# Cross-attention and a per-unit FFN on one core: mask added on VectorE, row maximum subtracted on GpSimd, values built early, and separate orders for fill, loop and drain

### What is the reference?

```python
q = layernorm(x) @ Wq.T; k = ctx @ Wk.T; v = ctx @ Wv.T        # 16 heads of 32
logits = einsum('bhqd,bhkd->bhqk', q, k) / sqrt(32)
logits = where(mask == 0, -1e9, logits)
probs = softmax(logits)                                         # 77 keys in a row
x = x + einsum('bhqk,bhkd->bhqd', probs, v) @ Wo.T
s = layernorm(x) @ Win + bin                                    # 64 units
h = relu(s[..., None] * W1 + b1)                                # 16 inner values a unit
g = einsum('btmh,mh->btm', h, W2) + b2
x = x + g @ Wout + bout
```

### What does the change do?

1. **Mask.** The mask matmul is gone from `logits`. VectorE adds the mask while it reads the logits out of PSUM, into `probs`, and takes the maximum from there; GpSimd subtracts it. `logits` k waits for the addition of half k-2 alone.
2. **Values.** `wv` and `wo` are transposed and the values of all batches computed in step -2. Twelve DMAs place batch 0 in `v_now` (step -2), one copies it to the second buffer and twelve place batches 1 to 3 in `v_blocks` (step 0). In the loop a refill is one DMA of 128 rows of 3072 bytes. `h_normal` 0 of step 0 waits for `v_placed`, since `h_normed` and `h_parts` share memory with `v_all`. The sixteen DMAs of `wout` move into step 0, ahead of `turn_p`.
3. **Orders.** Each engine has three lists: fill (steps -2 to 0), loop (1 to 13) and drain (14 to 17).

```diff
+            def subtract(step, k):                      # GpSimd
+                pool.wait_ge(max_done, n + 1)
+                top = row_max[:, k, :, :].rearrange("p b h -> p (b h)").unsqueeze(2).broadcast_to([P, 2 * HC, KEYS])
+                pool.tensor_tensor(block_of(k), block_of(k), top, ALU.subtract).then_inc(shifted, 1)
...
             def maxima(step, k):                        # VectorE
                 dve.wait_ge(lg_ready, n + 1)
-                dve.tensor_reduce(top, logits, AX.X, ALU.max).then_inc(max_done, 1)
                 if not (isinstance(n, int) and n < 4):
                     dve.wait_ge(p_lowered, n - 3)
-                dve.wait_ge(max_done, n + 1)
-                dve.tensor_tensor(probs_of(k), logits, top.unsqueeze(3).broadcast_to([P, 2, HC, KEYS]), ALU.subtract)\
-                    .then_inc(shifted, 1)
+                dve.tensor_tensor(probs_of(k), logits, mask_bias[:, g.slot, k // 2, :].unsqueeze(1).unsqueeze(1)
+                                  .broadcast_to([P, 2, HC, KEYS]), ALU.add).then_inc(masked, 1)
+                dve.wait_ge(masked, n + 1)
+                dve.tensor_reduce(top, probs_of(k), AX.X, ALU.max).then_inc(max_done, 1)
...
             def logits(step, k):                        # TensorE
-                    pe.wait_ge(shifted, n - 1)
+                    pe.wait_ge(masked, n - 1)
...
-                    pe.matmul(bank.rearrange("p (h k) -> p h k", k=KEYS), ident16[:, :],
-                              mask_bias[:, g.slot, t, :].unsqueeze(1).broadcast_to([P, HC, KEYS]), start=True, stop=False)
                     for m, (qp, kp) in enumerate(((0, 0), (0, 1), (1, 0))):
                         last = pe.matmul(bank, qT[:, g.parity, qp, c, rows], k_blocks[:, buffer, kp, c, :],
-                                         start=False, stop=(m == 2))
+                                         start=(m == 0), stop=(m == 2))
...
+            def place_values(step):                     # SP, step -2
+                sp.wait_ge(pool_const, 15)
+                mm.wait_read(sp, step, "v", 0)
+                for i, (n, h, key, first, size) in enumerate(CUTS):
+                    sp.dma_start(v_now[first:first + size, 0, i, :], v_all[key:key + size, 0, h, :])\
+                        .then_inc(v_ready[0], 16)
+            def place_rest(step):                       # SP, step 0, after turn_p 3
...
+                sp.dma_start(v_now[:, 1, :, :].rearrange("p i n -> p (i n)"),
+                             v_now[:, 0, :, :].rearrange("p i n -> p (i n)")).then_inc(v_ready[1], 16)
...
+                for i, (n, h, key, first, size) in enumerate(CUTS):
+                    sp.dma_start(v_blocks[first:first + size, :, i, :], v_all[key:key + size, 1:B, h, :])\
+                        .then_inc(v_placed, 16)
             def next_values(step):                      # SP, in the loop
...
+                    sp.dma_start(v_now[:, buffer, :, :].rearrange("p i n -> p (i n)"),
+                                 v_blocks[:, batch - 1, :, :].rearrange("p i n -> p (i n)")).then_inc(v_ready[buffer], 16)
```

More of the change, by code:

```diff
@@ L68 @@
 ALL = (AHEAD, FRONT, SOFT, BACK, FFN)
+FILL, LOOP, DRAIN = "fill", "loop", "drain"
 FIRST_FULL = 2
@@ new lines, in place_wout, with fill_step @@
+            def place_wout(step):
+                if step.i != 0:
+                    return
+                sp.wait_ge(wout_high, 1)
+                sp.wait_ge(wout_low, 1)
+                for j in range(J):
+                    for part in range(2):
+                        sp.dma_start(wout[unit_rows(j, part), :], wout_parts[MJ * j:MJ * (j + 1), part, :])\
+                            .then_inc(wout_placed, 16)
+            def fill_step(step):
+                ahead, soft, late = (AHEAD in step.parts, SOFT in step.parts, LATE in step.parts)
+                if soft:
+                    place_wout(step)
+                    turn_p(step, 0)
+                    turn_p(step, 1)
+                    turn_p(step, 2)
+                    turn_p(step, 3)
+                    place_rest(step)
+                if late:
+                    place_values(step)
+                if ahead:
+                    turn_x(step, 0)
+                    turn_x(step, 1)
+                    turn_x(step, 2)
+                if soft:
+                    turn_h(step, 0)
+                    turn_h(step, 1)
+                if ahead:
+                    turn_x(step, 3)
+                if soft:
+                    next_values(step)
@@ L489, in one_step, with loop_step @@
+            def loop_step(step):
+                ahead, soft, back, ffn = (AHEAD in step.parts, SOFT in step.parts, BACK in step.parts, FFN in step.parts)
                 if back:
@@ L491, in one_step @@
                     turn_p(step, -3)
+                if ffn:
+                    store(step, 0)
+                if back:
                     turn_p(step, -2)
@@ L1119, in one_step @@
                 if soft:
[L1120 to L1129 removed]
+                    h_means(step, 0)
+                if front:
+                    q_low(step, 3)
+                if ffn:
+                    output(step, 3)
+            run(dve, fill_step, loop_step, drain_step)
         @block.tensor
```

849 lines of the change are left out of this document (646 added, 203 removed).

### What did one profiled run look like?

One profiled execution on the slowest core, in us unless ns is written; L12 is line 12 of the kernel. 1 busy time (PEld: TensorE's weight loads), 2 busy tenths in 40 slices (PEclk: granted clock), 3 DMA queues, 4 the chain that ended last, 5 costly groups with the idle time before them and its releaser, 6 DMA issues.

```text
span 979.1 us, 17043 instructions
## 1 busy us (share of the span) xinstructions
PE 799.1 (82%) x5778; PEld 382.9 (39%) x5778; DVE 660.0 (67%) x1199; ACT 536.4 (55%) x835; POOL 529.1 (54%) x499
## 2 busy tenths in 40 slices
PE   6257769897989799797989796988989798987745
PEld 5123334444444445252534343443535353533221
DVE  2145257876787778686878777676888687776632
ACT  2344245746666566657484757456665748363712
POOL 5124028664757565656575665556575657455520
PEclk9678979998999999899999999898999899998988
DMA  9513026483847567564858394655666585626231
GB/s 338 129 45 59 4 54 129 89 188 76 187 101 174 103 146 136 94 146 104 185 105 177 84 190 96 133 133 115 152 129 127 112 175 113 124 58 137 60 101 44
DMA packets 336084, 118.78 MB, mean 121 GB/s; under 512 B 324652, under 2 KB 325316, under 8 KB 335992
## 3 DMA queue, kind: packets, MB, share of 16 engines
q1 hardware_dynamic: 335415, 116.97, 54.7%
q10 hardware_dynamic: 576, 0.64, 0.2%
HBM read 22.64 MB, written 16.78 MB: 40 GB/s over the span
## 4 chain that ended last, share of the span: by engine, by line
PE 50%; DVE 10%; issue 10%; POOL 9%; SPq 8%; ACT 7%; DMA 5%; ACTq 0%; POOLq 0%; DVEq 0%
PE mm_banks L1189 12%; PE tr_banks L1189 10%; PE lg_banks L1226 5%; SPq L413 5%; PE mm_banks L1244 5%; PE mm_banks L1290 5%; POOL p_parts L609 4%; POOL probs L603 3%; PE mm_banks L1301 3%; ACT inner L781 2%; PE tr_banks L1281 2%; PE lg_banks L1223 2%; DVE probs L984 2%; DVE row_max L980 2%; PE mm_banks L1181 2%
## 5 line engine op out<-in xcount | busy, mean ns | idle before, releaser
L609 POOL TENSOR_TENSOR p_parts<-probs,p_parts 128x616 f16<-128x616 f32 x128 | 172.6, 1355 | 89.0 <-ACT p_parts L761 87.5
L1189 PE MATMUL tr_banks<-xT,wqT 128*128 128x512 f16 x768 | 179.2, 388 | 32.9 <-DMA xT<-x_parts 27.8
L603 POOL TENSOR_TENSOR probs<-probs,row_inv 128x616 f32<-128x616 f32 x128 | 154.3, 1216 | 66.9 <-DVE row_inv L1000 66.9
L1189 PE MATMUL mm_banks<-woT,aT 128*128 128x512 f16 x768 | 173.4, 383 | 10.4 <-DVE aT L1006 5.6
L1226 PE MATMUL lg_banks<-k_blocks,qT 128*128 128x308 f16 x768 | 151.0, 313 | 0.0
L753 ACT ACTIVATE probs<-probs 128x616 f32<-128x616 f32 x128 | 89.4, 710 | 72.3 <-DVE probs L984 71.7
L587 POOL TENSOR_TENSOR x_parts<-x_normed,x_parts 128x512 f16<-128x512 f32 x64 | 74.0, 1156 | 101.5 <-ACT x_parts L722 101.3
L1189 PEld LDWEIGHTS tr_banks<-xT,wqT 128*128 128x128 f16 x768 | 73.8, 99 | 135.3 <-issue 48.3
L984 DVE TENSOR_TENSOR probs<-lg_banks,row_max 128x616 f32<-128x616 f32 x128 | 102.4, 800 | 32.6 <-POOL p_parts L609 22.5
L761 ACT ACTIVATE p_parts<-probs 128x616 f16<-128x616 f32 x128 | 90.9, 710 | 49.7 <-POOL probs L603 45.6
L1189 PEld LDWEIGHTS mm_banks<-woT,aT 128*128 128x128 f16 x768 | 74.5, 98 | 103.8 <-issue 14.4
(11 more groups left out here) (93 smaller groups left out, 990.9 us busy)
## 6 DMA issues: line engine op xcount, KB each, us to landing
xr<-in_x SPq DMA_DIRECT2D x32, 512.0 KB, 5.7
out_x<-xr SPq DMA_DIRECT2D x32, 512.0 KB, 2.9
pT<-p_parts SPq DMA_TRANSPOSE x128, 3.6
k_blocks<-kT_all SPq DMA_DIRECT2D x32, 38.5 KB, 2.3
pT<-in_L_xattn_Wk SPq DMA_DIRECT2D x1, 1024.0 KB, 8.9
pT<-in_L_xattn_Wq SPq DMA_DIRECT2D x1, 1024.0 KB, 13.0
wv_raw<-in_L_xattn_Wv SPq DMA_DIRECT2D x1, 1024.0 KB, 15.2
hT<-in_L_xattn_Wo SPq DMA_DIRECT2D x1, 1024.0 KB, 16.5
```

Source lines behind the costliest of these rows:

```text
L603: pool.tensor_tensor(block_of(k), block_of(k), inv, ALU.mult).then_inc(probs_ready, 1)
L609: pool.tensor_tensor(p_parts[:, k % PS, 1, 0:2 * LW], probs[:, k % 4, :], p_parts[:, k % PS, 0, 0:2 * LW], ALU.subtract).then_inc(p_lowere ...
L1189: last = pe.matmul(bank, stationary(a, c), moving(b, c), start=(n == 0), stop=(n == len(passes) - 1))
```

### How fast was the old version?

| | us |
|---|---|
| median of 3 runs (lowest, highest) | 976.37 (975.87, 976.71) |
| the profiled execution | 980.87 |
| its span, first to last instruction | 979.1 |
| busy: PE, DVE, ACT, POOL | 799.1, 660.0, 536.4, 529.1 |
| granted TensorE clock, mean | 0.928 |

### What was predicted before the run?

TensorE led the chain, but a step was 16.5 of VectorE, GpSimd and ScalarE chain plus 33.4 of TensorE. Fill -17, loop -10, drain -6 sum to -33: 947.9 profiled, 943.5 median; range 928 to 958.

### Did it help?

Run time went down by 3.3%.

The changed kernel takes 943.25 us at the median (941.48 to 948.66) against 976.54 (975.87 to 976.93) for the kernel before on the same chip: a ratio of 0.967, 95% interval 0.963 to 0.971. The forecast was 943.5. Its profiled execution took 944.61, with a span of 942.9.

What follows compares the result with a forecast made beforehand.

Steps and rivals of the forecast that it cites:

- Loop, -10: Twelve loop steps: 12 x 51.0 plus 10 for restarts gives 622 against 632.
- Refills: 20 predicted: Loop: with one DMA for twelve, the 20 us of six late `hT` go.
- TensorE part of 33.5: Loop step, out 0 to wo 1: masks and moved logits, plus 1.2 waiting ahead of wo 0, make 33.5.
- waiting part of 16.5: Loop step, wo 1's end to out 0: a chain through VectorE, GpSimd and ScalarE takes 16.5.
- allowance of 1.0: Loop step: 1.0 added for late `ffn_in`, lower clock, reload 1 and `x_statistics`, making 51.0.
- two lost covers: Loop step: work that hid waits ahead of wo 0 and out 0 is gone, using up the mask's gain.
- Fill, -17: Fill to step 1's end: `pv` near 108 gains 19, 2 given back; bounds -27 and -5.
- 2 were given back behind `place_rest`: Fill, step 0: `place_rest`, 11 on SP, delays `turn_x` and `h_normal` 0 waits to 119; costs 2.
- Drain, -6: Drain: q 3 and out 3 fill a wait, masks go, divides start earlier; -6, bounds -12 and +3.
- Not all of the mask's time came back: Rival, loop gets all the mask's time: step 47.8, loop -48, 905 in all; 15%.
- GpSimd's queue: Rival, loop: GpSimd's queue makes `hT` late every step; at 55 a step, 991 in all; 11%.
- VectorE is shut out by GpSimd: Rival, at every scaling of the sums: 2.2 a step, +26, 970 in all; 8%.

Runs made afterwards that it cites:

- b_refill1: The kernel before, with each later refill of v_now made by one transfer from the other buffer instead of twelve: 956.85 us, ratio 0.982.
- a_sub_dve: The changed kernel with the mask matmul back on TensorE and VectorE, not GpSimd, subtracting the maximum: 973.78 us, ratio 0.999 to the kernel before.
- a_l7: The changed kernel with logits 7 moved on TensorE to between pv and wo 0 in the loop: 939.98 us, ratio 0.964 to the kernel before.
- a_mask_pe: The changed kernel with the mask matmul back on TensorE while VectorE still adds the mask: 972.6 us, ratio 0.997 to the kernel before.
- v_mix: The changed kernel with a reordered fill and steps 1 to 13 as in the kernel before, single refills kept: 935.19 us, ratio 0.960 to the kernel before.

### Why the prediction came out right

The forecast of 943.5 and the median of 943.25 agree more closely than the terms behind them: -8.1 for -10, -21.5 or -17.6 for -17, -6.6 for -6. That closeness is luck; the sizes and most of the mechanism are not.

**Loop, -10 (measured -8.1).** Both halves of the sum were measured apart. Refills: 20 predicted, 21.8 by the traces and 17.9 by the medians in the old order (b_refill1). Steps: 51.0 predicted against 49.91, 13 more over twelve; between the two kernels with single refills it is 623.91 - 610.26 = 13.7. In step 5 the TensorE part of 33.5 measured 33.26 (330.66 to 363.92) and the waiting part of 16.5 measured 17.42 (313.24 to 330.66). Over the ten steps without a restart they average 33.7 and 17.7, so the allowance of 1.0 was a little small; in it are `ffn_in`, 0.87 late in step 5, and `pre` at the lower clock.

A step without a restart takes 50.11 in the old order with single refills (b_refill1), 52.78 in the new one with the mask matmuls (a_sub_dve) and 51.35 without them. So the new orders cost 2.7 a step and the mask gives back 1.4; the prediction had, by its own sum (51.0 - 49.9 + 2.1), 3.2 and 2.1. That the orders use up the mask's gain is shown by these three. That two lost covers are where it goes is shown only in part: the idle ahead of wo 0 is there (1.48), but a_l7 covered most of it again and a step fell by 0.36, not by the 1.2 that the sum had for it. The lower clock (last section) is another place, which the prediction had only inside its allowance. What the prediction did not see is that in the new order a refill of twelve costs 6.2 (37.2 for six), not 3.3: the new orders need the single refills.

**Fill, -17 (measured -21.5, or -17.6 against the same fill in b_refill1).** `x_normal` 0 started at 47.22 for 51, and the way points behind it were each some 4 early too: `q` 59.17 for 63, the first addition 80.17 for 84, `pv` 104.21 for 108. The prediction took the 11.9 from `x_normal` 0 to `q` from the old fill; in the new one `q` waits last for `woT`, and that the distance is the same is luck. Two terms were mis-sized and nearly cancel. The mask, given nothing here, is worth 4.3 to 5.8 in the fill (a_sub_dve, whose step 1 ends at 164.08, and a_mask_pe, 165.57). And 2 were given back behind `place_rest`, where step 1's logits wait 8.30: `turn_x` stands behind it on SP, and `x_part` 2 on ScalarE waits 6.92 for that, with the probabilities of halves 4 and 5 behind it in the queue.

```profile
115.81 0.63 ACT L933 ACTIVATE x_parts<-x_normed 128x512 f16<-128x512 f32 x1 [6.92 <-DMA xT<-x_parts]
```

**Drain, -6 (measured -6.6)**; 3.7 of it are the mask matmuls.

**Rivals.** Not all of the mask's time came back: its matmuls cost 18.7 in the loop, but the orders that go with it took more (641.62 - 610.26 = 31.4 with single refills in both). GpSimd's queue did not make steps 55 long, and giving its subtract to VectorE changes nothing (a_sub_dve); the mechanism is real, though: in the old orders steps are 60.5. VectorE is shut out by GpSimd at some scalings, in both kernels. The line in the kernel before and in the changed one (count, busy us, mean ns), then min, median and max of the changed one in ns:

```profile
L997 DVE TENSOR_SCALAR row_sum<-row_sum 128x16 f32<-128x16 f32 x64 | 30.6, 478 | 2.2
L1325 DVE TENSOR_SCALAR row_sum<-row_sum 128x16 f32<-128x16 f32 x64 | 25.7, 401 | 2.2
L1325 DVE TENSOR_SCALAR row_sum<-row_sum x64: 174/300/1200, 86.3 to 884.2; 128x16 f32<-128x16 f32 x64
```

The median rose from 176 to 300, but the mean fell from 478 to 401, and all 64 together from 30.6 us to 25.7, with GpSimd 28% busier in a step (41.34 against 32.28). The prediction read the cost from the median, which hides it: at 174 ns each, the 64 would have taken 11.1 us before. That the longest takes 1200 ns, about one GpSimd subtract (1219), agrees with the rule of the Trainium skill, page "SBUF — State Buffer", section "Who interferes with whom". The new addition took 736 to 801 ns and the reduction 794 to 796, over 128 of each: neither was ever shut out, as the prediction expected. The price of that rival, 26 us, did not come.

### What carries over to other kernels?

Price a new order by itself, and each edit in the old order. Here the new orders alone cost 40 us in the loop, and the mask edit in the old orders 151 in all: each would have been thrown away alone, and the single refills kept (18 gained). The three together bring the loop below the old one (623.91 against 632.02), but not below the old order with single refills (610.26); v_mix, which joined those steps to the new fill, did not get that loop either (621.20). A queue of small transfers costs what stands behind it, and that changes with the order: the same twelve were worth 18 to 41 us in the kernels where the refill ended last, and 3 where something else did. After a wait is taken from a fill, look for the next one on the same chain: 15 us on the first addition became 9 at the end of step 1.

### What was not expected of the hardware?

In the changed kernel TensorE is at its lower level (1.2 of 2.4 GHz) for more of each step. It worked 1.49 of the 5.16 between 313.24 and 318.40; then the granted clock was 0.50 and two `pre` took 1.26. With logits 6 in the same place, the kernel before with single refills worked about 2.5 of 5.35 and two `pre` took 0.60, but there too the level fell behind them:

```profile
232.49 0.60 PE L1287 MATMUL tr_banks<-s_parts,spread 128*128 128x512 f16 x2 [2.87 <-DVE s_parts L1045]
```

```profile
227.14:232.49 5.35, 2.48 (x21) 1.16 (x19) 4.92 (x11) 3.72 (x7) 2.71 (x4) 1.00 0.46 104
233.09:236.30 3.21, 3.21 (x12) 1.55 (x11) 2.24 (x6) 2.93 (x6) 1.84 (x2) 0.50 0.36 82
```

So the fall is not new: it came behind the first two `pre` there and ahead of them here. The mean clock of a step without a restart is 0.97 or 1.00 in that kernel's loop and 0.93 in the changed kernel's. No run holds the clock fixed, so how much of the 13.7 between the two loops is the clock is open. An estimate from the two steps of a_mask_pe, ten times 1.2, would make it most of it. A restart of the loop cost between 3.1 and 8.2 us in kernels with the same lap length, 14.5 for two in v_mix against 7.7 in the changed kernel.
